# Keeping the sorted source list on chip and storing gathered rows 1024 at a time

## What was changed

The tile of sorted keys outlives the first stage. TensorE transposes it in eight pieces of 128 x 128 (two "flat" units), and VectorE masks the sources out of PSUM into the other half of the tile, laid out so that partition p holds eight neighbouring positions of each 1024. GpSimd copies 128 x 8 indices out of it ahead of each eight gathers. A store now takes 1024 rows (640 bytes a partition, before 320), there are two row buffers in place of four, and the list in DRAM, its store and its loads are gone. A batch is 16 gathers as before.

```diff
-MB = 4
-R3 = 4
+MB = 8
+R3 = 2
@@
-        M["order"] = dram("order", [E2, 1], I32)
@@
+        M["key"] = res.enter_context(nc.sbuf_tensor("c_key", [P, 2, E2 // P], F32))
@@
+def sources(M):
+    return M["key"][:, 1 - SORTED, :].bitcast(I32).rearrange("p (j b) -> p j b", b=MB)
@@ TensorE, first stage
+                    elif u.kind == "flat":
+                        pe.wait_ge(s_list, 1)
+                        room_in(u)
+                        rows = key[:, SORTED, :].rearrange("j (p b) -> j b p", b=MB)
+                        for g in range(G):
+                            m = pe.transpose(ps[:, g * P:(g + 1) * P], rows[:, u.i * G + g, :], ident[:, :])
+                        m.then_inc(s_full[u.bank], 1)
@@ VectorE, first stage
-                    nc.vector.tensor_tensor(key[:, 0, :].bitcast(I32), key[:, u, :].bitcast(I32), low13[:, 0:1].broadcast_to([P, C]), ALU.bitwise_and).then_inc(s_list, 1)
+                    elif u.kind == "flat":
+                        filled(dve, u)
+                        nc.vector.tensor_tensor(sources(M)[:, :, i * G:(i + 1) * G].rearrange("p j b -> p b j"), ps[:, :].bitcast(I32).rearrange("p (b j) -> p b j", b=G),
+                                                low13[:, 0:1, None].broadcast_to([P, G, P]), ALU.bitwise_and).then_inc(s_free[u.bank], 1)
@@ GpSimd, expert stage
                 def gather(j, r):
 
-                    pool.wait_ge(s_idx[r], j * 16 + 16)
+                    pool.wait_ge(s_put[r], j * 16)
                     pool.sem_inc(s_go, 1)
-                    pool.wait_ge(s_put[r], j * 16)
+                    nc.gpsimd.tensor_copy(gi[:, r, :], lists_of[:, bass.ds(j * R + r, 1), :].rearrange("p o b -> p (o b)")).then_inc(s_idx[r], 1)
+                    pool.wait_ge(s_idx[r], j + 1)
                     pool.sem_inc(s_go, 1)
                     for b in range(MB):
                         pool.indirect_dma_start(er[:, r, b, :], None, M["row_dram"],
@@ SyncE, expert stage
-                def list_of(j, r):
-                    sp.dma_start(gi[:, r, :], M["order"][bass.ds((j * R + r) * (P * MB), P * MB), :].rearrange("(p b) o -> p (b o)", p=P)).then_inc(s_idx[r], 16)
@@
                     for r in range(R):
                         store(j, r)
-                        list_of(j + 1, r)
```

More of the change, by code:

```diff
@@ L319 @@
 class Plan:
-    READS = {"yT": 1, "x": 1, "k": 1, "kv": 2, "ctx": 1, "kvT": 1, "mixw": 1, "q": 2, "qT": 1, "mix": 1, "y2T": 1, "m1": 1, "m2": 1, "turn": 1}
+    READS = {"yT": 1, "x": 1, "k": 1, "kv": 2, "ctx": 1, "kvT": 1, "mixw": 1, "q": 2, "qT": 1, "mix": 1, "y2T": 1, "m1": 1, "m2": 1, "turn": 1, "flat": 1}
     def __init__(self):
@@ L450, in sorting, with ends_of_turn @@
             out += [("along", n, a, 0) for a in range(LC)]
-        return out + [("list", n, 0, 0) for n in range(2)]
+        return out + [("list", 0, 0, 0)] + [("flat", n, 0, 0) for n in range(2)]
+def ends_of_turn(n, back):
+    u = LC * (LC + 1) // 2 % 2
+    for r in range(1, n + 1):
+        if r < n or back:
+            u = (1 - u + r) % 2
+        if r < n:
+            u = (1 - u + LC) % 2
+    return u, 1 - u
+SORTED = (ends_of_turn(LP, 1)[1] + LC) % 2
+def sources(M):
+    return M["key"][:, 1 - SORTED, :].bitcast(I32).rearrange("p (j b) -> p j b", b=MB)
 def conv_and_mixer(nc, A, M):
@@ L488, in conv_and_mixer @@
         xg = sb("xg", [W1E, NB, B, D])
-        key = sb("key", [P, 2, C])
+        key = M["key"]
         flip = sb("flip", [P, LP + 2])
@@ L601, in conv_and_mixer @@
         s_below = sem("s_below_c")
-        s_put = sem("s_put_c")
         def used(b):
@@ L614, in emptied @@
             eng.wait_ge(s_free[u.bank], u.free)
[L616 to L624, removed]
         def rows_of(i):
@@ L685, in unit @@
                         sp.dma_start(M["om_dram"][:, i * G:i * G + T, :], h[:, i % 2, 0:T, :]).then_inc(s_om[i % 2], 16)
-                    elif u.kind == "list" and u.i == 1:
-                        sp.wait_ge(s_list, 1)
-                        sp.dma_start(M["order"].rearrange("(p c) o -> p (c o)", p=P), key[:, 0, :].bitcast(I32)).then_inc(s_put, 16)
                 sp.dma_start(we[0:ED, :], A["We"]).then_inc(s_w, 16)
@@ L705, in _ @@
                     sp.wait_ge(s_om[b], 16 * used(b))
-                sp.wait_ge(s_put, 16)
                 sp.wait_ge(s_late, 16)
@@ L1152, in along, with listed @@
                             o.sign(o.half(u, x), flip[:, 2 + n:3 + n]).then_inc(s_ready[x], 1)
[L1154 to L1164, removed]
-                    nc.vector.tensor_tensor(key[:, 0, :].bitcast(I32), key[:, u, :].bitcast(I32), low13[:, 0:1].broadcast_to([P, C]), ALU.bitwise_and).then_inc(s_list, 1)
+                def listed():
+                    dve.wait_ge(s_key, max(o.done))
+                    dve.sem_inc(s_list, 1)
+                    z.done(nc.vector.tensor_scalar(key[:, 1 - SORTED, :], key[:, SORTED, :], FIRST_OUT, None, ALU.is_lt))
+                    z.last()
+                    z.done(nc.vector.tensor_reduce(M["below"][:, 0:1], key[:, 1 - SORTED, :], AX.X, ALU.add))
+                    z.last()
+                    dve.sem_inc(s_below, 1)
                 def moments(x, n, T):
@@ L1290, in unit @@
                     elif u.kind == "list":
-                        listed(i)
+                        listed()
+                    elif u.kind == "flat":
+                        filled(dve, u)
+                        nc.vector.tensor_tensor(sources(M)[:, :, i * G:(i + 1) * G].rearrange("p j b -> p b j"), ps[:, :].bitcast(I32).rearrange("p (b j) -> p b j", b=G),
+                                                low13[:, 0:1, None].broadcast_to([P, G, P]), ALU.bitwise_and).then_inc(s_free[u.bank], 1)
                 def units(k, p):
@@ L1314, in _ @@
                 dve.wait_ge(s_rest, 1)
+                for n in range(2):
+                    emptied(dve, find("flat", n))
                 dve.wait_ge(s_below, 2)
@@ L2073, in gat_edges_and_experts @@
         s_idx = [sem(f"s_ei{r}") for r in range(R)]
+        lists_of = sources(M)
         s_get = [sem(f"s_get{r}") for r in range(R)]
@@ L2132, in store @@
                                  er[:, r, :, :].rearrange("p b c -> p (b c)")).then_inc(s_put[r], 16)
-                for r in range(R):
-                    list_of(0, r)
                 sp.dma_start(ends[:, :], A["ei"][1].rearrange("(p c) -> p c", p=P)).then_inc(s_ends, 16)
```

## What the kernel has to compute

```python
h = (x_flat @ W_gat).reshape(M, HEADS, NUM_EXPERTS)
a_src = (h * att_src).sum(-1)
a_dst = (h * att_dst).sum(-1)
e = leaky_relu(a_src[src] + a_dst[dst], negative_slope=0.2)
ee = jnp.exp(e - segment_max(e, dst)[dst])
alpha = ee / (segment_sum(ee, dst)[dst] + 1e-16)
agg = segment_sum(h[src] * alpha[:, :, None], dst)
# gates from the two best of LayerNorm(agg); then, for each of four experts
hh = gelu(x @ W1[ei] + b1[ei]); out = out + g[..., None] * (hh @ W2[ei] + b2[ei])
```

## Baseline

| what | us |
|---|---|
| median of 3 runs | 3414.53 |
| lowest, highest | 3380.23, 3414.98 |
| profiled execution | 3410.1 |
| its span in the trace | 3408.3 |
| first and last gather of edge rows (line 2108) | 1908.8, 3084.5 |
| busy in the span: PE, DVE, GpSimd, ACT | 2530.7, 1586.0, 1700.3, 754.2 |

### One profiled run, no edit

The page is one execution under the profiler, slowest core; times in us unless marked ns, Lnnn a source line. Parts: engine busy times, 40 slices in busy tenths (PEclk is TensorE's granted clock), DMA queues, the critical chain, the costliest instruction groups (busy, mean ns, idle before and its releaser), DMA issues. The chain is left out here.

```text
span 3408.3 us, 32206 instructions
## 1 busy us (share of the span) xinstructions
PE 2530.7 (74%) x10462; PEld 1838.7 (54%) x10462; DVE 1586.0 (47%) x3177; ACT 754.2 (22%) x1226; POOL 1700.3 (50%) x1686
## 2 busy tenths in 40 slices
PE   3788898889999999989676247877677777767008
PEld 2566776777777777767465134444344444445006
DVE  6675555545544554544499111221122221213894
ACT  1222333223332333332233000111010111101005
POOL 1344554445544555554244456666566666661521
PEclk8788998899998999999877568888788878888559
DMA  7443347333333333332222411221122222211536
GB/s 222 144 127 113 118 126 241 99 98 109 110 101 91 104 106 108 101 92 84 90 93 73 76 26 33 39 39 34 31 39 34 38 39 34 39 33 35 168 120 279
DMA packets 246448, 314.03 MB, mean 92 GB/s; under 512 B 96866, under 2 KB 194808, under 8 KB 245274
## 3 DMA queue, kind: packets, MB, share of 16 engines
q0 software_dynamic: 68416, 133.35, 16.1%
q1 hardware_dynamic: 133482, 138.19, 13.3%
q10 hardware_dynamic: 44400, 40.56, 3.8%
HBM read 241.05 MB, written 70.90 MB: 92 GB/s over the span
## 5 line engine op out<-in xcount | busy, mean ns | idle before, releaser
L720 POOL DMA_INDIRECT c_xg<-xn_dram,src x784 | 791.6, 1010 | 753.1 <-PE ps_a L756 523.1
L2108 POOL DMA_INDIRECT er<-row_dram,gi x784 | 740.1, 944 | 438.3 <-issue 429.3
L2163 PE MATMUL ps_em<-zT_all,ew 128*128 128x512 f32 (+1 forms) x832 | 477.5, 719 | 223.0 <-issue 172.5
L745 PE MATMUL ps_e<-c_we,c_eaT 65*128 65x256 f32 x1568 | 412.1, 410 | 117.8 <-DVE c_xg L1075 108.7
L2323 DVE TENSOR_TENSOR eo<-ps_en,eb_r 128x1024 f32<-128x1024 f32 (+1 forms) x52 | 60.5, 1163 | 861.5 <-DMA gw<-in_gW 766.4
L2163 PEld LDWEIGHTS ps_em<-zT_all,ew 128*128 128x128 f32 x832 | 187.3, 237 | 487.4 <-issue 429.1
L745 PEld LDWEIGHTS ps_e<-c_we,c_eaT 65*128 65x128 f32 x1568 | 309.3, 203 | 199.2 <-issue 157.4
L756 PE MATMUL ps_a<-c_xg,c_inwin 128*128 128x256 f32 x1568 | 396.4, 398 | 2.5 <-issue 1.7
L2228 ACT ACTIVATE hid<-ps_em,eb 128x512 f32<-128x512 f32 (+1 forms) x208 | 135.7, 662 | 1119.9 <-PE ps_em L2163 620.6
L756 PEld LDWEIGHTS ps_a<-c_xg,c_inwin 128*128 128x128 f32 x1568 | 312.6, 203 | 72.9 <-issue 29.6
L2182 PE MATMUL ps_en<-ew,hid 128*128 128x256 f32 x1568 | 351.0, 382 | 0.6 <-DVE deg L2298 0.6
(11 more groups left out here) (287 smaller groups left out, 2854.5 us busy)
## 6 DMA issues: line engine op xcount, KB each, us to landing
c_eaT<-in_eaT SPq DMA_DIRECT2D x98, 256.0 KB
eo_dram<-eo ACTq DMA_DIRECT2D x48, 512.0 KB
eo<-eo_dram SPq DMA_DIRECT2D x8, 2048.0 KB
c_xg<-xn_dram,src POOLq DMA_INDIRECT x784
er<-row_dram,gi POOLq DMA_INDIRECT x784
c_xl<-xn_dram SPq DMA_DIRECT2D x24, 512.0 KB
c_xm<-xm_dram SPq DMA_DIRECT2D x24, 512.0 KB
erow<-c_none ACTq DMA_DIRECT2D x1, 10240.0 KB
```

Of the source, the lines that this page charges most:

```text
L720: pool.indirect_dma_start(xg[:, k % NB, b, :], None, M["xn_dram"], bass.IndirectOffsetOnAxis(ap=M["src1"][:, k * B + b:k * B + b + 1], axi ...
L745: t = pe.matmul(ps_e[x][:, b * D:(b + 1) * D], eaT[:, k % 2, x * HB + b, :], we[:, :], start=True, stop=True)
L2108: pool.indirect_dma_start(er[:, r, b, :], None, M["row_dram"], bass.IndirectOffsetOnAxis(ap=gi[:, r, b:b + 1], axis=0)).then_inc(s_get[r], 16)
L2163: m = pe.matmul(ps_m[n % (KE - 1)][:, 0:w], w1[:, e, k, c * P:(c + 1) * P], xT[:, k, at], start=(k == 0), stop=(k == KD - 1))
```

## On the chip

The kernel now needs 2.8% more time.

The changed kernel takes 3499.76 us (median of 10 runs, 3480.49 to 3512.02) against 3405.77 us for the kernel before (10 runs, 3380.23 to 3418.59): a ratio of 1.0275, with a 95% interval of 1.0243 to 1.0308. It is slower by about 94 us.

The account below looks back on a forecast made before the run. The prediction took GpSimd's gathers plus pauses to bound the expert stage; added work of about +15 us against some 10 us relief from fewer DMAs gave 3420 us, range 3290 to 3475, with 0.40 for within 1%.

Parts of the forecast that it names:

- That gathers and pauses set the expert stage: Expert stage: goes by 16 gathers, about 20 us, plus GpSimd's 4.02 us pause; 49 batches, 23.67 us apart, fill 1176 us.
- the same pace: Expert stage, GpSimd: the gathers stay at 784 with unchanged pace, batches beginning 23.67 us apart before the change.
- The price of the copies: GpSimd, inside the batch: 98 small added copies at 0.2 to 0.4 us each, 20 to 40 us together.
- The strongest slower way: GpSimd: each copy waits for VectorE and the semaphore, 0.9 us, 98 times, 88 us, for 3500 us; slower overall had 0.28.
- The strongest faster way: Batch pauses: instructions get through, pause falls from 4 to about 1 us, 49 times, for 3270 us; over 1% faster had 0.32.
- The first stage within 3 us: First stage: loses one masking operation and a DRAM store, gains eight transposes and two operations, all within 3 us.
- The relief from fewer DMAs, 10 us,: Whole kernel: dropping 196 list loads and half of the stores gives a small relief, say 10 us.
- That instructions "seem to arrive late": TensorE, expert stage: during gathers matmuls come singly, 1.51 us apart without a wait shown, as instructions arrive late until GpSimd pauses.

## Review

### Why the prediction was wrong

The forecast was no change (3420 us, at most 3475); measured were 3499.76 us, slower by 2.75%. The main cause is that the change broke a rhythm: before it, a short pause of GpSimd came ahead of nearly every batch of 16 gathers, and the other engines did their work around that pause; after it, 29 of 48 batches follow without a pause.

*That gathers and pauses set the expert stage* held. When the kernel before was freed of the pace, so that GpSimd gathered almost without a pause, it took 3780.02 us (one execution) against 3423.55. In that run TensorE did 174 matmuls in 200 us while gathers ran and 944 after them. The forecast's picture of it was too simple. It let TensorE's matmuls come singly as long as gathers run, 1.51 us apart; in the rows 1.51 us is the idle time ahead of two of them, whose starts lie 1.4 to 2.1 us from the next, and earlier in the same batch TensorE did 32 matmuls in 7.07 us.

*That the gathers keep "the same pace"* is the step that failed. The pause of 4.02 us was carried over, as if it belonged to each batch. But GpSimd pauses only if the `give` of a unit (VectorE's bias addition, which lets one more batch go) has not come when a batch ends. In the kernel before it nearly always comes after the end: 42 of 48 gaps are of 2.4 to 7.2 us. In the changed kernel 29 gaps hold only the copy. TensorE starts a median of 10 matmuls in the batches behind them, against 77 to 79 in each batch behind a pause, and 12 gaps of 15.4 to 17.6 us pay for it. This is the main cause of the 94 us. A wait added to the changed kernel, which holds each batch back until the rows of the one before are stored, brings the short pauses back and with them 3412.96 us, 0.9976 of the kernel before, with every copy still in place. The stage from first gather to its end goes from 1340.7 to 1234.5 us, more than the 102.7 us that the change had added; so this wait gives a steadier pace than the kernel before had, and not only the old one back.

*The price of the copies*, 0.2 to 0.4 us each, was too low: a gather behind a copy starts 0.68 us later (0.19 us for the copy, and a gap of 0.79 us in place of 0.30 us), 67 us for 98. The forecast's sum did not even take its own price, as it set 15 us for all added work where the copies alone were put at 20 to 40. The Trainium skill, "GPSIMD Engine Reference", section 2.1 on instruction dispatch, says that a wait on a GpSimd instruction's semaphore passes only when its data has landed on chip; the trace agrees, as the gap behind a copy fell from 0.79 to 0.16 us once no gather waited for it. On paper the 67 us are most of the loss, but this term does not explain the time. With the copies moved one group ahead a copy costs 0.06 us and the kernel took 3517.26 us, a ratio of 1.0265; with no copies at all, the lists brought by DMA, it took 3552.01 us, 1.0403. The copies' own time was seen only where the rhythm is steady: with the added wait in both, the kernel with copies took 3412.96 us and the one with lists by DMA 3376.83 us, 36 us apart. Yet copies can break the rhythm: put into the kernel before, with nothing else changed, they made it slower by a ratio of 1.0328, about 112 us.

*The strongest slower way*, copies of 0.9 us each for 3500 us, came close to the measured time by luck: no row gave the 0.9 us, a copy moves the next gather by 0.68 us, and the kernel whose copies cost 0.06 us was as slow. *The strongest faster way*, that the pause might fall away and save time, had the sign wrong: pauses fell away and that cost time, since they are when the other engines get on.

*The first stage within 3 us* was not contradicted: the first gather starts at 1896.8 to 1917.4 us in the kernels with transposes and at 1908.8 us in the kernel before. *The relief from fewer DMAs, 10 us,* was not measured by itself; the kernel without copies and with the added wait is 1.3% faster than the kernel before, but part of that may be the wait, with which the experts end 21 us behind the last gather and not 62 us.

*That instructions "seem to arrive late"* is not borne out by the trace. In the changed kernel VectorE stood for 24.09 us ahead of an operation whose input was ready 28.81 us before it started; the signal that it waited for, a semaphore raised by TensorE, came only 0.02 us before the start. In the kernel before, TensorE's signal for a finished unit is raised over 3 us after the last matmul of the unit in 41 of 45 units computed while gathers ran, and within 0.02 us in the seven after the last gather. The Trainium skill, "Runtime: NRT & Kernel Launch", section "Instruction fetch mechanics", says that each engine refills a small instruction memory in 16 KiB blocks over a DMA queue of its own, and that a taken branch out of its window has to wait for a block. The trace agrees with the size of a block: the first instruction queue of the changed kernel moved 1.43 MB in 87 packets, 16.4 KB each. But no packet of an instruction queue started between 2519.2 and 2574.8 us, so none came during or at the end of that stall (2533.19 to 2557.27 us), and the trace has no branch on TensorE, VectorE and ScalarE in this stage. In the kernel before none started between 2205.5 and 2252.0 us, while TensorE's matmuls came singly from 2238 to 2247 us and in a row again from 2247.85 us on.

Three things stay open. Why TensorE's signals come late while gathers run is not shown, nor whether the matmuls themselves end late, as the profile only models their ends. Nor is it shown why a signal sometimes gets through during a batch: in the kernel before they nearly all come about 2.9 us after the last gather, while with groups of eight and lists by DMA, at the same 19.67 us a batch, 19 of 48 gaps have no pause. And the added wait was not tried in the kernel before, so no run shows what the change costs when both kernels have it.

### What to carry to other kernels

Where one engine is paced by another and also hinders it, do not add durations: look at whether each batch starts after a pause, and count the gaps by size before and after. A short pause that looks like waste may be what the others live on; so force it by a wait on something of the batch's own (here the store of its rows) rather than leave it to a race. When undoing one part of a change gives a slower kernel than the whole change, the parts do not add up, and the question is which state they share.

### What the runs showed of the hardware that was not expected

In the kernel without the pace, gathers of 80-byte rows at one per 1.25 us slow TensorE, VectorE and ScalarE to a fifth or less of their rate (174 matmuls against 944 in 200 us), although the DMA engines are busy for only 0.17 of that time. The granted TensorE clock is 0.57 there, between its two levels (1.2 and 2.4 GHz), and 1.00, the upper level, once TensorE runs without gaps. In the changed kernel VectorE and ScalarE were seen waiting for semaphores of TensorE that come late: in one stretch the semaphore for finished counts was raised 28.79 us after the last matmul, and within 0.02 us once the gathers were over. An added wait of GpSimd made a kernel of 3552.01 us one of 3376.83 us.
